# Cross attention on one core: sums of exponents by a product with ones, division on the heads, two units per step

**Profiler page.** One profiled execution on the slowest core, in us unless ns is written; L12 is line 12 of the kernel. 1 busy time (PEld: TensorE's weight loads), 2 busy tenths in 40 slices (PEclk: granted clock), 3 DMA queues, 4 the chain that ended last, 5 costly groups with the idle time before them and its releaser, 6 DMA issues. The chain is left out here.

```text
span 4183.3 us, 59882 instructions
## 1 busy us (share of the span) xinstructions
PE 3366.6 (80%) x21894; PEld 2624.4 (63%) x21894; DVE 2265.2 (54%) x5590; ACT 1472.4 (35%) x4550; POOL 720.8 (17%) x544
## 2 busy tenths in 40 slices
PE   6996584878999996687888986853883869999996
PEld 3664473656777774455888884652772657777774
DVE  4666203656666666423777774752434764455553
ACT  1211132434444444111333333421531445455452
POOL 2331102001222221000111110013003002222231
PEclk9997797779999997888899998965996989999998
DMA  2001481001000000000000000012311010000000
GB/s 79 1 1 63 129 269 29 1 27 40 9 13 9 13 5 22 36 0 20 15 12 12 12 5 10 1 62 70 117 49 44 1 45 15 8 12 12 8 5 24
DMA packets 94129, 136.44 MB, mean 33 GB/s; under 512 B 14898, under 2 KB 72186, under 8 KB 93712
## 3 DMA queue, kind: packets, MB, share of 16 engines
q1 hardware_dynamic: 87696, 124.65, 9.4%
q0 software_dynamic: 6144, 7.96, 0.7%
HBM read 116.44 MB, written 18.02 MB: 32 GB/s over the span
## 5 line engine op out<-in xcount | busy, mean ns | idle before, releaser
L2185 POOL TENSOR_TENSOR probs<-probs,softmax_small 100x722 f32<-100x722 f32 x256 | 356.0, 1391 | 958.8 <-DVE softmax_small L2126 958.8
L380 PE MATMUL bank<-Wv_hi,context_hi_lo 128*128 128x512 f32 (+3 forms) x960 | 323.8, 383 | 64.3 <-DVE context_hi_lo L2062 36.0
L1125 ACT ACTIVATE probs<-scores,softmax_small 100x100 f32<-100x100 f32 (+2 forms) x720 | 240.5, 361 | 279.7 <-DVE softmax_small L1151 279.7
L380 PE MATMUL bank<-context_hi_lo,Wk_hi 128*128 128x362 f32 x1152 | 323.8, 362 | 2.9 <-DVE values L2101 2.0
L244 POOL TENSOR_TENSOR rstd<-rstd,minus_half 100x4 f32<-100x4 f32 x56 | 56.8, 1014 | 1159.8 <-DVE rstd L231 1159.5
L1596 ACT ACTIVATE probs<-scores,softmax_small 100x361 f32<-100x361 f32 x256 | 141.7, 559 | 323.7 <-DVE softmax_small L1717 323.7
L2033 ACT ACTIVATE probs<-probs,softmax_small 100x361 f32<-100x361 f32 x256 | 150.8, 591 | 290.1 <-DVE softmax_small L2115 290.1
L380 PEld LDWEIGHTS bank<-Wv_hi,context_hi_lo 128*128 128x128 f32 (+1 forms) x960 | 174.4, 185 | 105.3 <-issue 46.2
L1497 PE MATMUL bank<-values,probsT 128*100 128x64 f32 (+1 forms) x1536 | 175.0, 270 | 50.3 <-DVE probsT L1729 50.2
L1497 PEld LDWEIGHTS bank<-values,probsT 128*100 128x100 f32 (+1 forms) x1536 | 170.1, 186 | 66.2 <-DVE heads_out L1741 45.6
L380 PEld LDWEIGHTS bank<-context_hi_lo,Wk_hi 128*128 128x128 f32 x1152 | 194.8, 190 | 25.5 <-DVE values L2101 3.9
(11 more groups left out here) (387 smaller groups left out, 7805.0 us busy)
## 6 DMA issues: line engine op xcount, KB each, us to landing
w<-in_L_ffn_W SPq DMA_DIRECT2D x32, 1024.0 KB, 7.0
contextT<-in_ctxT SPq DMA_DIRECT2D x64, 361.0 KB, 3.0
w<-in_L_ffn_moe_w SPq DMA_DIRECT2D x16, 1024.0 KB, 9.3
L_expert_in<-zero SPq DMA_DIRECT2D x8, 500.0 KB
expert_in<-L_expert_in SPq DMA_DIRECT2D x8, 500.0 KB
L_expert_out<-expert_out SPq DMA_DIRECT2D x8, 500.0 KB
L_xattn_Wq<-in_L_xattn_Wq SPq DMA_DIRECT2D x2, 1024.0 KB
L_xattn_Wo<-in_L_xattn_Wo SPq DMA_DIRECT2D x2, 1024.0 KB
```

Source lines behind the costliest of these rows:

```text
L380: ins = pe.matmul(out, lhsT, rhs, start=(i == 0), stop=(i == len(pairs) - 1))
L1125: ins = act.activation(p[0:n, h, 0:n], S[:, h // 4, h % 4, :], ACT.Exp, bias=sm[0:n, 1, h:h + 1], scale=0.25, accum_out=sm[0:n, 2, h:h + 1])
L2185: pool.tensor_tensor(p, p, small[n % 5][0:T, 3, :].unsqueeze(2).broadcast_to([T, 2, S2]), ALU.mult).then_inc(normalised.tick(), 1)
```

**Starting point.**

- time, median of 3 runs: 4187.19 us (4186.46 to 4192.65)
- profiled execution: its own time: 4184.65 us
- profiled execution: span: 4183.3 us
- TensorE products busy: 3366.6 us (80% of the span)
- TensorE weight loads busy: 2624.4 us (63%)
- VectorE busy: 2265.2 us (54%)
- ScalarE busy: 1472.4 us (35%)
- GpSimd busy: 720.8 us (17%)

**Reference program.**

```python
qh = (q @ Wq + bq).reshape(*q.shape[:-1], H, HD)      # H, HD = 16, 64
kh = (k @ Wk + bk).reshape(*k.shape[:-1], H, HD)
vh = (v @ Wv + bv).reshape(*v.shape[:-1], H, HD)
attn = jnp.einsum('bqhd,bkhd->bhqk', qh, kh) * TAU
attn = jnp.where(mask, -jnp.inf, attn)
p = jax.nn.softmax(attn, axis=-1)
out = jnp.einsum('bhqk,bkhd->bqhd', p, vh).reshape(*q.shape[:-1], H * HD)
return out @ Wo + bo
```

**Modification.** Three things change in the function, and the function moves ahead of another one in the file.

- Each step handles two units: two scores, then two heads (of units n-4 and n-3), the projections of both, and two transposes (of units n-2 and n-1) at the end of the step.
- The exponents are no longer summed by ScalarE. TensorE multiplies the transposed exponents by a tile of ones as well, into the same PSUM bank beside the heads.
- GpSimd no longer divides the probabilities. VectorE takes the reciprocal of the sums in PSUM and multiplies the heads by it as it copies them out. The transposes wait for the exponents themselves.

The pieces of the values also move by one unit (`r - 1` becomes `r - 2`).

```diff
-        small, oT = s.ring("softmax_small", 5, [P, 4, 2]), s.ring("heads_outT", 2, [P, FC, T])
+        top, oT = s.ring("neg_max", 5, [P, 2]), s.ring("heads_outT", 2, [P, FC, T])
+        ones, inverse = s.sb("ones", [P, HD]), s.sb("inverse_sums", [P, T])
...
-            if 0 <= r - 1 < len(PIECES) and b + 1 < B:
-                values(b + 1, *PIECES[r - 1], r - 1)
+            if 0 <= r - 2 < len(PIECES) and b + 1 < B:
+                values(b + 1, *PIECES[r - 2], r - 2)
...
             def transposes(n):
...
-                        pe.wait_ge(*normalised.at(n + 1))
+                        pe.wait_ge(*exp_done(n))
...
             def heads(n):
...
-                for kc, (k0, kn) in enumerate(KEY_CHUNKS):
-                    for i in range(2):
-                        ins = pe.matmul(bank.t[i * HD:(i + 1) * HD, 0:T],
-                                        v[b % 2][0:kn, kc, (2 * u + i) * HD:(2 * u + i + 1) * HD],
-                                        pT[n % 2][0:kn, kc, i, :], start=(kc == 0), stop=(kc == KC - 1))
+                for col, weight in ((0, lambda kn, kc, h: v[b % 2][0:kn, kc, h * HD:(h + 1) * HD]),
+                                    (P, lambda kn, kc, h: ones[0:kn, :])):
+                    for kc, (k0, kn) in enumerate(KEY_CHUNKS):
+                        for i in range(2):
+                            ins = pe.matmul(bank.t[i * HD:(i + 1) * HD, col:col + T], weight(kn, kc, 2 * u + i),
+                                            pT[n % 2][0:kn, kc, i, :], start=(kc == 0), stop=(kc == KC - 1))
                 ins.then_inc(bank.full, 1)
...
-            for n in range(-UNITS, N + 5):
-                if 0 <= n < N:
-                    scores(n)
-                if n >= 5 and (n - 5) % UNITS == UNITS - 1:
-                    k.nxt.tensor((n - 5) // UNITS, one)
-                if n >= 4 and (n - 4) % UNITS == UNITS - 1:
-                    out((n - 4) // UNITS)
-                if 0 <= n - 3 < N:
-                    heads(n - 3)
-                if 0 <= n - 2 < N:
-                    transposes(n - 2)
-                ahead(n, queries, keys, values, lambda b: None)
+            for n in range(-UNITS, N + 6, 2):
+                for i in range(2):
+                    if 0 <= n < N:
+                        scores(n + i)
+                for i in range(2):
+                    if 0 <= n - 4 < N:
+                        heads(n - 4 + i)
+                if last_of(n - 5) >= 0:
+                    k.nxt.tensor(last_of(n - 5), one)
+                for i in range(2):
+                    ahead(n + i, queries, keys, values, lambda b: None)
+                if last_of(n - 3) >= 0:
+                    out(last_of(n - 3))
+                for i in range(2):
+                    if 0 <= n - 2 < N:
+                        transposes(n - 2 + i)
...
             def exponents(n):
...
-                    ins = act.activation(p[0:T, i, :], source[:, i, :], ACT.Exp, bias=sm[0:T, 1, i:i + 1],
-                                         scale=-1.0 if masked else 1.0, accum_out=sm[0:T, 2, i:i + 1])
+                    ins = act.activation(p[0:T, i, :], source[:, i, :], ACT.Exp, bias=top[n % 5][0:T, i:i + 1],
+                                         scale=-1.0 if masked else 1.0)
...
             def heads(n):
...
-                dve.tensor_copy(oT[b % 2][:, u, :], one.tile(key)[:, 0:T]).then_inc(one.free(key), 1)
+                if n >= 1:
+                    dve.wait_ge(*one.emptied(("heads", n - 1)))
+                dve.reciprocal(inverse[:], one.tile(key)[:, P:P + T]).then_inc(inverse_done.tick(), 1)
+                dve.wait_ge(*inverse_done.at(n + 1))
+                dve.tensor_tensor(oT[b % 2][:, u, :], one.tile(key)[:, 0:T], inverse[:], ALU.mult
+                                  ).then_inc(one.free(key), 1)
...
         def gpsimd():
-            for n in range(N + 4):
-                if n >= 4 and (n - 4) % UNITS == UNITS - 1:
-                    k.nxt.gpsimd((n - 4) // UNITS)
-                if n < N:
-                    p = probs[n % 4][0:T]
-                    pool.wait_ge(*inverse_done.at(n + 1))
-                    pool.tensor_tensor(p, p, small[n % 5][0:T, 3, :].unsqueeze(2).broadcast_to([T, 2, S2]),
-                                       ALU.mult).then_inc(normalised.tick(), 1)
+            for b in range(B):
+                k.nxt.gpsimd(b)
```

More of the change, by code:

```diff
@@ L1814, in gpsimd @@
                     queries(*q_at(n))
[L1816 to L1840, removed]
-        small, oT = s.ring("softmax_small", 5, [P, 4, 2]), s.ring("heads_outT", 2, [P, FC, T])
[L1842 to L1866, removed]
-            if 0 <= r - 1 < len(PIECES) and b + 1 < B:
-                values(b + 1, *PIECES[r - 1], r - 1)
[L1869 to L1919, removed]
-                    for i in range(2):
[L1921 to L1929, removed]
-                        pe.wait_ge(*normalised.at(n + 1))
[L1931 to L1945, removed]
-                for kc, (k0, kn) in enumerate(KEY_CHUNKS):
-                    for i in range(2):
-                        ins = pe.matmul(bank.t[i * HD:(i + 1) * HD, 0:T],
-                                        v[b % 2][0:kn, kc, (2 * u + i) * HD:(2 * u + i + 1) * HD],
-                                        pT[n % 2][0:kn, kc, i, :], start=(kc == 0), stop=(kc == KC - 1))
-                ins.then_inc(bank.full, 1)
-            def out(b):
-                bank = one.claim(pe, ("out", b))
-                pe.wait_ge(*one.emptied(("heads", (b + 1) * UNITS - 1)))
-                if b == 0:
-                    pe.wait_ge(*wo_loaded.at(1))
-                gemm(pe, bank.t[0:T, 0:D], [(oT[b % 2][:, c, :], wo[:, c, :]) for c in range(FC)]).then_inc(bank.full, 1)
-            k.cur.tensor_rest(one)
-            pe.wait_ge(*wq_loaded.at(1))
-            pe.wait_ge(*w_lo.at(2))
-            pe.wait_ge(*pad_set.at(2))
-            for n in range(-UNITS, N + 5):
-                if 0 <= n < N:
-                    scores(n)
-                if n >= 5 and (n - 5) % UNITS == UNITS - 1:
-                    k.nxt.tensor((n - 5) // UNITS, one)
-                if n >= 4 and (n - 4) % UNITS == UNITS - 1:
-                    out((n - 4) // UNITS)
-                if 0 <= n - 3 < N:
-                    heads(n - 3)
-                if 0 <= n - 2 < N:
-                    transposes(n - 2)
-                ahead(n, queries, keys, values, lambda b: None)
-        def scalar():
-            def context(b):
-                act.wait_ge(*ctx_loaded.at(b + 1))
-                if b >= 2:
-                    act.wait_ge(*one.full(("k", b - 2, FC - 1)))
-                act.activation(parts[b % 2][:, 0, :, 0:S2], ctx[:], ACT.Copy).then_inc(ctx_hi.tick(), 1)
-            def queries(g, m):
-                turn, src = g * FC + m, one.tile(("q", g, m))[:, 0:GC]
-                act.wait_ge(*one.full(("q", g, m)))
-                if turn >= QRING:
-                    act.wait_ge(*two.full(("scores", q_last(turn - QRING))))
-                if biased:
-                    if turn == 0:
-                        act.wait_ge(*bq_loaded.at(1))
-                    ins = act.activation(q[turn % QRING][:, 0, :], src, ACT.Identity, bias=bq[:, m:m + 1])
-                else:
-                    ins = act.activation(q[turn % QRING][:, 0, :], src, ACT.Copy, scale=SCALE)
-                ins.then_inc(q_hi.tick(), 1)
-            def keys(b, m):
-                turn, src = b * FC + m, one.tile(("k", b, m))[:, 0:S2 + 1]
-                act.wait_ge(*one.full(("k", b, m)))
-                if turn >= KRING:
-                    act.wait_ge(*two.full(("scores", turn - KRING)))
-                if biased:
-                    if turn == 0:
-                        act.wait_ge(*bk_loaded.at(1))
-                    ins = act.activation(kT[turn % KRING][:, 0, :], src, ACT.Identity, bias=bk[:, m:m + 1])
-                else:
-                    ins = act.activation(kT[turn % KRING][:, 0, :], src, ACT.Copy)
-                ins.then_inc(k_hi.tick(), 1)
-            def values(b, kc, lo, i):
-                if biased:
-                    return
-                k0, kn = KEY_CHUNKS[kc]
-                act.wait_ge(*one.full(("v", b, i)))
-                if i == 0 and b >= 2:
-                    act.wait_ge(*one.full(("heads", (b - 1) * UNITS - 1)))
-                if i == 0 and b < 2:
-                    act.wait_ge(*w_lo.at(2))
-                act.activation(v[b % 2][0:kn, kc, lo:lo + BANK], one.tile(("v", b, i))[0:kn, :],
-                               ACT.Copy).then_inc(one.free(("v", b, i)), 1)
-            def exponents(n):
-                sm, p = small[n % 5], probs[n % 4]
-                if masked:
-                    source, done = p[0:T], exps_done.tick()
-                    act.wait_ge(*two.emptied(("scores", n)))
-                else:
-                    source, done = two.tile(("scores", n))[0:T, :, 0:S2], two.free(("scores", n))
-                    act.wait_ge(*max_done.at(n + 1))
```

(144 more changed lines are left out.)

306 lines of the change are left out of this document (added).

**Forecast.** The prediction took TensorE to bound both changed stages. Its terms summed as 4187 + 128 - 38 - 51 + 4 = 4230 us; it predicted 4225 us, with a range of 4168 to 4285.

**After the run.** The kernel now needs 1.4% more time.

The changed kernel takes 4251.12 us (median of 4 runs, 4235.06 to 4255.69) against 4187.08 us before (4 runs): a ratio of 1.0143, 95% interval 1.0115 to 1.0171, so about 60 us slower (64 by the medians). The profiled execution's span is 4254.4 us against 4183.3 us.

What follows compares the result with a forecast made beforehand.

Steps and rivals of the forecast that it cites:

- the products with ones: On TensorE, a second set of six products per unit adds about 0.5 us a unit, 128 us over 256 units.
- The limit: In both changed stages TensorE, busy 97.66 of 100 us, sets the time; GpSimd, busy 27.81, isn't the limit.
- Fewer changes between kinds of product: On TensorE, two units per step halve the switches from one product kind to another: about 0.15 us a unit, 38 us off.
- The waits: TensorE's heads wait for the transposed probabilities' copy, 0.24 us on average; the new order takes back 0.2 us a unit, 51 us.
- VectorE's new work: VectorE gains a reciprocal and loses a small one; it has room, with some new waits for PSUM banks, 4 us added.
- The forecast's own rounding: The terms for both stages summed to 4230 us, but the time predicted was 4225 us.
- The route by which it would have ended faster: Half the idle time before scores and heads is real, 81 us, and 61 us of stalls go: about 4173 us; faster 0.25.

**Why the prediction was right, and where its sizes were off.**

The forecast was 4225 us, slower, within 4168 to 4285; measured were 4251. The direction, the main cost and the reason hold; the price of the products with ones decides the outcome, and the smaller terms were off in both directions.

**The limit.** The forecast said that TensorE bounds both stages, so that a freed GpSimd gains nothing. Shown: GpSimd's busy time in a stretch of 100 us of layer 1 fell from 27.81 to 0.00 us, and the kernel got slower; without VectorE's 200 us of reciprocals, but with the products, it still took 4231 us, 1.11% more than before (0.90 to 1.32). With two units per step and no products with ones, the kernel took 4112.06 us with GpSimd's division, ScalarE's sums and VectorE's small inverse, and 4101.75 without them all: together they are worth some 10 us, with overlapping intervals.

**The main cause: the products with ones, put at 128 us.** They are six more products per unit on the engine that is the limit. Taken out with nothing else in the way (heads copied out undivided with and without them) they cost 129.6 us, 4231.32 against 4101.75; from the first scores to the last heads of the two stages the traces differ by 129 us. The price of one block agrees: 0.52 us from the start of the ones to the start of the next block of the same shape, 256 times, 133 us. A product with ones costs as much as one with values, although all 64 of its result rows are the same row sum. The same sums on ScalarE, as a by-product of the exponents, had cost TensorE nothing.

For this price the Trainium skill has a rule: its page "FP8 and Floating Point Precision", section "TensorE Precision Notes", says that true FP32 takes four passes through the array. From it, an estimate: three pairs of products side by side, 3 x 4 x 100 columns at 2.4 GHz, make 0.50 us if a pass takes a column per cycle. The traces agree with 0.52 us at a granted clock of 1.00. Products in another format cost less per column in the same traces: two products of the scores side by side, which the kernel issues as float32r, take 0.17 us for 362 columns, two with ones 0.17 us for 100. Ones in float32r were not tried.

**Fewer changes between kinds of product, put at 38 us: right in kind, somewhat more in size.** A step of two units makes three changes fewer from one kind of product to another than two steps of one unit. With two units per step but scores and heads issued in alternation, which brings two of the three back, the blocks take 0.31 us more per step, 40 us in all. The third is the way into the scores, in the kernel before from the last product of the values (start us, length us):

```profile
1341.79 0.39 PE L380 MATMUL bank<-Wv_lo,context_hi_lo 128*128 128x512 f32 x1
1342.02 0.40 PE L380 MATMUL bank<-Wv_hi,context_hi_lo 128*128 128x512 f32 x1
1342.35 0.73 PE L1922 MATMUL scores<-kT,qT 64*100 64x362 f32 x6
```

Here 0.33 us pass, where the products of the values otherwise follow each other in 0.23; 128 x 0.10 = 13 us, read from these starts and not tested. Together some 53 us. The starts of single products in the steps that don't wait show where a change costs: the first product of the new kind comes 0.09 to 0.10 us later than one more of the old kind would, and the second pair of the new block another 0.05 us (heads) or 0.08 us (scores) later than the pairs behind it. The Trainium skill, page "TensorEngine Tiling (Array Packing)", section "Key Properties", states that changing the tiling mode drains TensorE. The trace agrees as far as it goes: scores use 64 rows of the array, heads 64 columns, transposes neither, and each change costs some 0.15 us; that this is the drain is the page's reading. The idle time that the profile puts to no wait, of the weight loads before scores and heads, fell by 137 us (162.5 to 25.4), far more than the kernel got for it: most of it lay under products still running. In the kernel before, these weight loads sat idle for 50.6 us of 400 us in layer 1, the products themselves, by their modelled ends, for 11.8.

**The waits, put at 51 us: too much, and sought in the wrong place.** Two units per step alone, with GpSimd's division kept, took 4112.06 us, 74 us less than before; less the 53 us for changes of kind, some 21 us are left, and that these are waits isn't shown. The forecast took one step in which the heads came 0.48 us late, because of the copy of the transposed probabilities, for every second step. But the profile of the kernel before names such a wait in 31 of 256 units, 12.1 us in all. And the waits that the profiles name for TensorE's products did not get less: over both stages they come to 36 us before, to 38 with two units per step alone and to 35 in the changed kernel. They moved. TensorE's time in both stages, from the first scores to the last heads, each block counted from its start to the start of the next, worked out from the starts of the products in the traces:

| us in both stages | scores | heads | ones | transposes | keys | values | other | all |
|---|---|---|---|---|---|---|---|---|
| before | 182.4 | 178.4 | - | 160.0 | 305.3 | 270.4 | 175.5 | 1272.0 |
| two units per step alone | 158.4 | 153.5 | - | 195.8 | 277.6 | 250.8 | 168.6 | 1204.7 |
| the change | 158.8 | 139.0 | 145.7 | 190.6 | 277.4 | 255.2 | 168.5 | 1335.2 |

("Other" is queries, output and norm; the ones end with the change of kind that the heads ended with before.) With two units per step, keys and values take 47 us less for the same products, and 36 us of it come back at the transposes. At the step's end the transposes need the bank that VectorE's copy of the keys frees. The largest waits that the profile names for TensorE, in the kernel before (972 to 1612 us, then 3472 to 4105) and with two units per step alone (980 to 1583, then 3432 to 4034; us in total, times, longest):

```profile
PE bank L1948 <- ACT probsT L2042: 8.4, 25, 0.9
PE bank L380 <- DVE heads_outT L2141: 4.7, 3, 1.6
...
PE bank L380 <- DVE heads_outT L2141: 7.6, 14, 1.5
...
PE bank L1434 <- DVE kT L1591: 14.3, 16, 1.0
...
PE bank L1434 <- DVE kT L1594: 12.6, 19, 1.0
PE bank L1448 <- DVE probsT L1639: 6.8, 14, 0.6
```

In the changed kernel the transposes' wait for the copy of the keys is 14.7 and 11.9 us. What shortened keys and values, beside the change of kind at their end and the waits for the copies of the heads (L2141) that are gone, was not tested.

**VectorE's new work, put at 4 us, too low.** The reciprocal was never priced. It takes 782 ns for 128 x 100 sums, where the one before took 155 ns for 100 x 2. Leaving it and the multiplication out of the changed kernel brought 20 us, with overlapping intervals, and 10 us if the two stages alone are compared; leaving them out where TensorE has no products with ones brought 43 us, clear of the scatter, and 30 in the stages. So off the limit it costs little, and it cost more where TensorE's step was shorter.

**The sum.** The forecast's terms, 128 - 38 - 51 + 4, make 43 us. As measured they are 130 for the products, 53 off for the changes of kind, 21 off for what else two units per step gained, 20 for the reciprocal and the multiplication, and 10 off for GpSimd's division with the sums and the inverse that went with it: 66, and the change measured 64. Against the forecast's terms the products cost 2 us more, VectorE's work cost 16 more and the term for the waits gave back 30 less; the changes of kind gave back 15 more, and what went with GpSimd's division, which had no term, 10. The forecast's own rounding took another 5 us off. That it came within 26 us is in part luck, since these errors stand against each other. The route by which it would have ended faster, at 4173 us, wanted 81 us from the changes of kind and 61 from the waits; the two together gave 74.

**What to carry to other kernels.**

Before work is moved to an engine, ask which engine ends each step: here a sum that comes as a by-product of a pass on an engine with room was cheaper than a product on the engine that is the limit, even though another engine was freed by it. A change that bundles two things is worth taking apart: here the order of two units per step alone gained 74 us and the new sums alone lost 139. Idle time of weight loads can lie under running products, as most of it did here, so the time from the start of one block to the start of the next gives the price of an order, and the idle time does not.

**What the hardware showed that was not expected.**

A reciprocal on VectorE is three times as dear as a copy or a multiplication of the same size: 782 ns for 128 x 100 out of PSUM, where copying the 128 x 100 heads out took 256 ns and multiplying them takes 262 ns. From 2 to 100 elements a row it grew from 155 to 782 ns, as an estimate 6.4 ns an element (627 / 98); the smaller one had 100 rows for 128 and was read from SBUF.

Two blocks of the same kind back to back save 0.15 us: 1.17 for 1.32 us with the scores, 1.19 for 1.34 with the heads.
